# One input tensor on two queues, a shared expert cut 128 + 48, six early units, and one residue on VectorE

## The chip, the cores and the metric

The kernel runs on the 8 cores of one Trainium2 chip. Each core works on 512 tokens of its own and the cores exchange nothing. The time is device microseconds of the slowest core for one execution. The span of a core is the time from its first to its last instruction in one profiled execution.

## What is computed

The reference normalizes the tokens and adds three things: the input, a complex linear recurrence over each sequence of 256 tokens, and a mixture of experts.

```python
xn = _layernorm(x, axis=-1)
x = x + _L0_attn_ref(xn, ...) + _L0_ffn_ref(xn, ...)

# the recurrence
Bu = einsum('hd,btd->bth', B_norm, inputs_c)
h = diag_lambda * h + bu_t                      # per time step
out = einsum('bth,dh->btd', hs, C_complex).real + inputs * D_skip

# the mixture: 64 experts of width 88, 8 chosen per token, and a shared expert of width 176
rw = _route(x, gate_w, gate_bias)               # sigmoid, best 4 of 8 groups, best 8 experts, normalized
expert_out = vmap(lambda g, u, d: silu(x @ g.T) * (x @ u.T) @ d.T)(Wg, Wu, Wd)
out = einsum('eth,te->th', expert_out, rw) + _mlp(x, Sg, Su, Sd)
```

## The kernel before, in words

All experts are computed for all tokens. The hidden width of the 64 experts, 64 x 88, is cut into 44 **units** of 128 hidden rows, and 4 units make a **group** (11 groups). The shared expert's 176 rows are two more units of 88 rows each, so units 0 and 1 are the shared expert and units 2 to 45 the routed ones. A unit `u` is: a gate product and an up product (each a weight tile times the 512 tokens), silu of the gate, times up, times the routing weight, and a down product that accumulates in `p_y`.

A float32 product is done as **three passes**: a number is split in a rounded part (`_hi`, type fp32r) and the residue (`_lo`), and the passes are hi x hi (L914), lo x hi (L915) and hi x lo (L916). The units of some groups (`FULL_GROUPS`) do their down product as one full float32 matmul instead (L950), which the trace shows as two records. For the weights, ScalarE makes the rounded part of a **block** (the gate, up or down tiles of one group; `block_hi`, L554) and GpSimd (POOL) the residue (`block_lo`, L446). Block 3i is the gate block of group i, 3i + 1 its up block, 3i + 2 its down block.

The head is: SyncE issues the loads of the tokens in two halves (L371), of `small` (shared expert, router, bias, columns; L372), of the gate and up blocks of group 0 as one transfer (L373), and then the rest. VectorE takes the statistics of a half (L675), GpSimd the power for the inverse deviation (L416), VectorE normalizes (`x_norm`, L704), TensorE transposes (L906), ScalarE writes `x_hi` (L561), VectorE copies `x_T` and makes `x_lo`. Ahead of and after the transposes TensorE runs dummy products on zeros (`warm`, L894). `first_gate_and_up` is unit 0 by hand, with the router's logits in its middle; its part that starts with the residue of the shared weights is L1010. ScalarE turns the logits to scores (L564), and a chain on VectorE makes the routing weights (L756 to L824), which TensorE transposes (`weight_turn`, L926) and ScalarE scales to `weight_T` (L632).

Since `weight_T` is there late, the first `EARLY` = 5 units run without it: ScalarE writes their silu (L577) and a copy of their up product (`up_out`, L582) to SBUF, GpSimd multiplies them (`pre_product`), and VectorE applies the weights later (`weighted`). From unit `EARLY` on, VectorE multiplies up by the weights out of the bank (`up`, L720) and by silu (`product`, L735). Gate products go to three banks in turn (`GATE_BANK`), up products to three others. A bank is free for the next unit (`wait_bank_free`) when its reader is done: for an early unit's gate bank ScalarE's silu, for a later unit's VectorE's product.

The order on each engine is written out by hand: for unit `u` TensorE does gate, up and then the down products of the units that `DOWN_TRAIL` puts there. `weight_turn` stands between the gate and the up of unit 7. ScalarE's other work hangs on the same unit numbers (`head`, `recurrence`, slots), and GpSimd's too (`between`).

## Time and profile before

| | us |
|---|---|
| median of 3 runs | 119.65 (119.54 to 120.45) |
| the profiled execution's own time | 119.88 |
| span of its slowest core (core 2) | 118.1 |
| spans of the 8 cores | 116.7 to 118.1 |
| TensorE busy, core 2 | 112.4 (95%) |
| GpSimd / VectorE / ScalarE busy, core 2 | 81.3 / 86.9 / 63.6 |

The profile is one execution. Its own time is 1.8 us above its longest span. Matmuls are pipelined: a record of a 128x512 pass lasts about 0.39 us, but the next one starts 0.23 us after it, so the distance between starts is what a pass costs.

### The profile page before, as it was taken

What the parts mean: (1) busy time and instruction counts of PE and PEld (TensorE: products, weight loads), DVE (VectorE), ACT (ScalarE), POOL (GpSimd) and SP (SyncE); (2) the same over time, 40 slices, a digit from 0 to 9 for tenths busy, and PEclk for the clock granted to TensorE, in tenths of its full rate; (3) what the DMA queues carried; (4) which work ended last, traced back from release to release, by engine and by line L of the source; (5) the groups of instructions that cost most, each with busy time, mean ns of one, the idle gap of its engine ahead of it and who ended that gap; (6) DMA issues with size and microseconds to landing.
All of it is one profiled execution on the core that took longest, in us unless ns stands there. A gap on an engine that the chain in (4) does not pass through costs nothing.

```text
span 118.1 us, 1499 instructions; the slowest of 8 cores (116.7 to 118.1 us)
## 1 busy us (share of the span) xinstructions
PE 112.4 (95%) x444; PEld 79.3 (67%) x444; DVE 86.9 (74%) x170; ACT 63.6 (54%) x120; POOL 81.3 (69%) x81
## 2 busy tenths in 40 slices
PE   6999999999999999599999999999999899999990
PEld 2357688566577678388777587876688575788770
DVE  0676994899624679665776899999899579898522
ACT  4038998474153989609837741726763613752100
POOL 4256999999700789997999879870849996553000
PEclk9999999999999999999999999999999999999999
DMA  2999980000250089700000019400034000000002
GB/s 86 124 311 287 330 308 4 0 0 6 29 237 0 0 283 233 289 0 6 0 0 0 0 31 329 176 0 0 6 96 171 0 0 0 0 0 0 0 0 89
DMA packets 2842, 10.12 MB, mean 86 GB/s; under 512 B 315, under 2 KB 1043, under 8 KB 2835
## 3 DMA queue, kind: packets, MB, share of 16 engines
q1 hardware_dynamic: 2835, 10.04, 27.5%
q8 instruction: 3, 0.05, 0.2%
q14 instruction: 4, 0.03, 0.1%
HBM read 9.78 MB, written 0.26 MB: 85 GB/s over the span
## 4 chain that ended last, share of the span: by engine, by line
PE 78%; POOL 11%; issue 4%; DMA 3%; DVE 1%; ACT 1%; SPq 0%; POOLq 0%; DVEq 0%
PE p_y L950 17%; PE p_u L914 8%; PE p_u L916 8%; PE p_u L915 7%; PE p_g L916 6%; PE p_g L915 6%; PE p_g L914 6%; POOL w_lo L446 5%; POOL hid_lo L479 4%; PE p_y L914 3%; PE p_y L916 3%; DMA x_in<-x_tok 3%; PE p_y L915 3%; PE p_s L914 2%; PE p_s L916 2%
## 5 line engine op out<-in xcount | busy, mean ns | idle before, releaser
L446 POOL TENSOR_TENSOR w_lo<-raw_w,w_hi 128x512 fp32r<-128x512 f32 x28 | 37.3, 1349 | 1.7 <-ACT w_hi L554 1.7
L720 DVE TENSOR_TENSOR up_w<-p_u,weight_T 128x512 f32<-128x512 f32 x41 | 28.0, 684 | 14.2 <-PE p_u L916 12.2
L577 ACT ACTIVATE p_g<-p_g 128x512 f32<-128x512 f32 x34 | 19.9, 585 | 22.6 <-PE p_g L916 22.6
L479 POOL TENSOR_TENSOR hid_lo<-hid,hid_hi 128x512 fp32r<-128x512 f32 x13 | 17.1, 1318 | 18.4 <-ACT hid_hi L588 18.4
L950 PE MATMUL p_y<-hid,raw_w 128*128 128x512 f32 x44 | 22.1, 592 | 0.0
L554 ACT CAST w_hi<-raw_w 128x512 fp32r<-128x512 f32 x28 | 17.4, 620 | 5.7 <-DMA raw_w<-routed 5.7
L914 PE MATMUL p_g<-x_hi,w_hi 128*128 128x512 f32 x37 | 20.3, 548 | 0.0
L914 PE MATMUL p_u<-x_hi,w_hi 128*128 128x512 f32 x44 | 17.9, 407 | 1.7 <-POOL w_lo L446 1.7
L735 DVE TENSOR_TENSOR hid<-p_g,up_w 128x512 f32<-128x512 f32 x26 | 17.9, 688 | 1.3 <-DVE up_w L720 0.5
L916 PE MATMUL p_u<-x_lo,w_hi 128*128 128x512 f32 x44 | 17.4, 396 | 0.0
L915 PE MATMUL p_u<-x_hi,w_lo 128*128 128x512 f32 x44 | 17.3, 394 | 0.0
L916 PE MATMUL p_g<-x_lo,w_hi 128*128 128x512 f32 x37 | 14.6, 394 | 0.0
L915 PE MATMUL p_g<-x_hi,w_lo 128*128 128x512 f32 x37 | 14.5, 392 | 0.0
L914 PEld LDWEIGHTS p_u<-x_hi,w_hi 128*128 128x128 f32 x44 | 8.3, 188 | 5.0 <-POOL w_lo L446 3.4
L914 PEld LDWEIGHTS p_g<-x_hi,w_hi 128*128 128x128 f32 x37 | 7.0, 188 | 4.9 <-issue 2.4
L950 PEld LDWEIGHTS p_y<-hid,raw_w 128*128 128x128 f32 x44 | 8.2, 188 | 2.7 <-issue 1.0
L915 PEld LDWEIGHTS p_g<-x_hi,w_lo 128*128 128x128 f32 x37 | 7.0, 189 | 4.3 <-issue 3.4
L916 PEld LDWEIGHTS p_u<-x_lo,w_hi 128*128 128x128 f32 x44 | 8.2, 187 | 2.0
L915 PEld LDWEIGHTS p_u<-x_hi,w_lo 128*128 128x128 f32 x44 | 8.3, 188 | 1.7
L916 PEld LDWEIGHTS p_g<-x_lo,w_hi 128*128 128x128 f32 x37 | 6.9, 187 | 1.6
L914 PE MATMUL p_y<-hid_hi,w_hi 128*128 128x512 f32 x20 | 8.0, 400 | 0.0
L916 PE MATMUL p_y<-hid_lo,w_hi 128*128 128x512 f32 x20 | 7.9, 393 | 0.0
(168 smaller groups left out, 178.6 us busy)
## 6 DMA issues: line engine op xcount, KB each, us to landing
raw_w<-routed SPq DMA_DIRECT2D x10, 768.0 KB, 8.1
raw_w<-routed SPq DMA_DIRECT2D x1, 512.0 KB, 7.1
x_in<-x_tok SPq DMA_DIRECT2D x2, 128.0 KB, 3.2
raw_w<-routed SPq DMA_DIRECT2D x1, 256.0 KB, 8.7
raw_lru<-lru_mats SPq DMA_DIRECT2D x1, 256.0 KB, 8.8
x_res<-x_feat SPq DMA_DIRECT2D x1, 256.0 KB, 12.9
y_feat<-early_up SPq DMA_DIRECT2D x2, 128.0 KB, 1.8
small_in<-small SPq DMA_DIRECT2D x1, 242.0 KB, 5.4
```

The costliest lines, as they stand in the source:

```text
L446: pool.tensor_tensor(block_part(b, 1), raw_block(b), block_part(b, 0).bitcast(F32), ALU.subtract).then_inc(w_lo_ready, 1)
L479: pool.tensor_tensor(hid_parts[1][:, u % RING, :], hid[:, u % RING, :], hid_parts[0][:, u % RING, :].bitcast(F32), ALU.subtract).then_inc( ...
L554: act.copy(block_part(b, 0), raw_block(b)).then_inc(w_hi_ready, 1)
L577: act.activation(early_silus[u][0:rows(u), :] if u < EARLY else gate, gate, ACT.Silu).then_inc(silu_ready, 1)
L720: dve.tensor_tensor(up_w[:, u % UP_RING, :], banks[UP_BANK[u]][:, :], weight_T[:, :], ALU.mult).then_inc(up_ready, 1)
L735: dve.tensor_tensor(hid_place(u), banks[GATE_BANK[u]][:, :], up_w[:, u % UP_RING, :], ALU.mult).then_inc(hid_ready, 1)
L914: pe.matmul(out_, w_hi, m_hi, start=start, stop=False)
L915: pe.matmul(out_, w_lo, m_hi, start=False, stop=False)
L916: return pe.matmul(out_, w_hi, m_lo, start=False, stop=stop)
L950: pe.matmul(p_y[:, :], full_down(u), hid_place(u), start=first, stop=last).then_inc(y_done, 1)
```

## The change

The tokens and `small` become one tensor, `tok_small`. The second half of the tokens is now loaded from ScalarE's queue, as that engine's first instruction. The gate block and the up block of group 0 are two transfers with a semaphore each. The shared expert is cut into 128 and 48 rows: unit 0 has 128, and the gate and up tiles of unit 1 stand side by side (48 columns, a gap of 16, 48 columns) and are one product of three passes into one bank, gate in rows 0 to 47 and up in rows 64 to 111. ScalarE's silu and `up_out` of unit 1 both read that bank. The residue of block 0 moves from GpSimd to VectorE, ahead of the routing chain. ScalarE does the first half of `x_hi` ahead of the shared expert's rounded part. `EARLY` goes from 5 to 6, `weight_turn` from unit 7 to unit 8, the first down products come later, and most of ScalarE's and VectorE's small recurrence steps move by one unit. `rates` on GpSimd goes behind the early products.

```diff
-    EARLY = 5
+    EARLY = 6
-    DOWN_TRAIL = ((7, 7), (10, 6), (11, 5), (15, 4), (40, 5), (U, 4))
+    DOWN_TRAIL = ((11, 7), (12, 6), (13, 5), (15, 4), (40, 5), (U, 4))
...
         def wait_block_lo(eng, b):
-            eng.wait_ge(w_lo_ready, BLOCK_ORDER.index(b) + 1)
+            if b == 0:
+                eng.wait_ge(first_lo_ready, 1)
+            else:
+                eng.wait_ge(w_lo_ready, BLOCK_ORDER.index(b))
...
-        HID_ORDER = [5, 2, 6, 3, 7, 4] + list(range(8, U))
+        HID_ORDER = [6, 2, 7, 3, 8, 4, 9, 5] + list(range(10, U))
...
             elif v in DVE_LO:
                 wait_lo(eng, v)
+            elif v == 1:
+                eng.wait_ge(early_ready, v + 1)
             elif v < EARLY:
                 eng.wait_ge(silu_ready, v + 1)
...
         def _(sp):
-            for h in range(2):
-                sp.dma_start(x_in[:, subs(h), :], x_tok[:, subs(h), :]).then_inc(x_loaded[h], 16)
-            sp.dma_start(small_in[:, :], small).then_inc(small_loaded, 16)
-            sp.dma_start(raw_w[:, 0, 0:2, :].rearrange("p k w -> p (k w)"),
-                         routed[0][:, 0:2].rearrange("p k c m -> p (k c m)")).then_inc(first_loaded, 16)
+            sp.dma_start(x_in[:, subs(0), :].rearrange("p s d -> p (s d)"), tok_small[:, 0:SUB * D // 2]).then_inc(
+                x_loaded[0], 16)
+            sp.dma_start(small_in[:, :], tok_small[:, SUB * D:]).then_inc(small_loaded, 16)
+            for kind in range(2):
+                sp.dma_start(raw_block(kind), routed[0][:, kind].rearrange("p c m -> p (c m)")).then_inc(
+                    first_loaded[kind], 16)
...
-            for b in HEAD_BLOCKS[:4]:
+            for b in HEAD_BLOCKS[1:4]:
                 block_lo(b)
-                if b == 1:
-                    rates()
-            for u in range(EARLY - 1):
+            for u in range(EARLY - 2):
                 pre_product(u)
             for b in HEAD_BLOCKS[4:]:
                 block_lo(b)
-            pre_product(EARLY - 1)
+            for u in range(EARLY - 2, EARLY):
+                pre_product(u)
+            rates()
             powers()
             lru_lo()
...
         def _(act):
+            act.dma_start(x_in[:, subs(1), :].rearrange("p s d -> p (s d)"), tok_small[:, SUB * D // 2:SUB * D]).then_inc(
+                x_loaded[1], 16)
...
-            act.wait_ge(small_loaded, 16)
-            act.copy(shared[0][:, :, :], raw_shared[:, :, :]).then_inc(shared_hi_ready, 1)
             for h in range(2):
                 act.wait_ge(x_turned, h + 1)
                 act.copy(x_hi[:, half(h)], p_x[h][:, 0:HALF_T]).then_inc(x_hi_ready, 1)
+                if h == 0:
+                    act.wait_ge(small_loaded, 16)
+                    act.copy(shared[0][:, :], raw_shared).then_inc(shared_hi_ready, 1)
...
+            wait_block_hi(dve, 0)
+            dve.tensor_tensor(block_part(0, 1), raw_block(0), block_part(0, 0).bitcast(F32),
+                              ALU.subtract).then_inc(first_lo_ready, 1)
...
             def gate_and_up(u):
+                if u == 1:
+                    wait_bank_free(pe, u, GATE_BANK[u])
+                    three_passes(banks[GATE_BANK[u]][0:MIXED, :], unit_weights(u, 0), x_parts, True, True).then_inc(
+                        g_ready, 1)
+                    return
...
-                    if u == RING + 1 and kind == 0:
+                    if u == RING + 2 and kind == 0:
                         weight_turn()
...
-            recurrence = {15: [(turned, "less_a")], 16: [(turned, "less_b")],
+            recurrence = {16: [(turned, "less_a")], 17: [(turned, "less_b")],
```

The first place is TensorE between the end of unit 0 and the up product of unit 2 (`p_g1` and `p_u1` are the banks of unit 1, `p_g2` and `p_u2` those of unit 2). Before:

```order
L914 MATMUL p_g1<-x_hi,shared_hi 88x512
L915 MATMUL p_g1<-x_hi,shared_lo 88x512
L916 MATMUL p_g1<-x_lo,shared_hi 88x512
L914 MATMUL p_u1<-x_hi,shared_hi 88x512
L915 MATMUL p_u1<-x_hi,shared_lo 88x512
L916 MATMUL p_u1<-x_lo,shared_hi 88x512
L914 MATMUL p_g2<-x_hi,w_hi 128x512
```

And now:

```order
L944 MATMUL p_g1<-x_hi,shared_hi 112x512
L945 MATMUL p_g1<-x_hi,shared_lo 112x512
L946 MATMUL p_g1<-x_lo,shared_hi 112x512
L944 MATMUL p_g2<-x_hi,w_hi 128x512
L945 MATMUL p_g2<-x_hi,w_lo 128x512
```

Three of the six passes of unit 1 are gone.

The second place is TensorE around `weight_turn`, which writes `p_s`. Before, from the last gate pass of unit 7 to the first gate pass of unit 8:

```order
L916 MATMUL p_g1<-x_lo,w_hi 128x512
L926 MATMUL p_s<-ident,weight 128x128 x4
L914 MATMUL p_u1<-x_hi,w_hi 128x512
L915 MATMUL p_u1<-x_hi,w_lo 128x512
L916 MATMUL p_u1<-x_lo,w_hi 128x512
L950 MATMUL p_y<-hid,raw_sdown 128x512 x2
L914 MATMUL p_g2<-x_hi,w_hi 128x512
```

And now, from the last gate pass of unit 8 to the first gate pass of unit 9:

```order
L946 MATMUL p_g2<-x_lo,w_hi 128x512
L956 MATMUL p_s<-ident,weight 128x128 x4
L944 MATMUL p_u2<-x_hi,w_hi 128x512
L945 MATMUL p_u2<-x_hi,w_lo 128x512
L946 MATMUL p_u2<-x_lo,w_hi 128x512
L985 MATMUL p_y<-hid,raw_sdown 128x512
L944 MATMUL p_g0<-x_hi,w_hi 128x512
```

Between the turn and the next unit's gate stand an up product and two down products before, an up product and one down product now; the other down product went ahead of the turn.

## Rows read from the trace of the kernel before

**Rows 1.** Spans and granted TensorE clock of the cores.
```profile
core 2: 118.1 us, clock 1.000
...
core 7: 116.7 us, clock 1.000
```

**Rows 2.** The page, part 1: busy us, share of the span, instructions.
```profile
PE 112.4 (95%) x444; PEld 79.3 (67%) x444; DVE 86.9 (74%) x170; ACT 63.6 (54%) x120; POOL 81.3 (69%) x81
```

**Rows 3.** Timeline of core 2, head: start, duration, instruction [idle before <-releaser].
```profile
3.65 0.49 DVE L675 BATCH_NORM_STATS2 stats<-x_in 128x6 f32<-128x128 f32 x2 [2.53 <-DMA x_in<-x_tok]
...
4.62 0.29 DVE L675 BATCH_NORM_STATS2 stats<-x_in 128x6 f32<-128x128 f32 x1 [0.20 <-DMA x_in<-x_tok]
...
9.25 0.62 ACT L554 CAST w_hi<-raw_w 128x512 fp32r<-128x512 f32 x1 [1.17 <-DMA raw_w<-routed]
...
9.30 0.44 PE L1010 MATMUL p_g<-x_hi,shared_lo 128*88 128x512 f32 x1
...
9.78 0.37 ACT L564 ACTIVATE p_s<-p_s 128x256 f32<-128x256 f32 x1
...
9.95 2.56 POOL L446 TENSOR_TENSOR w_lo<-raw_w,w_hi 128x512 fp32r<-128x512 f32 x2 [1.40 <-ACT w_hi L554]
...
10.08 0.60 ACT L554 CAST w_hi<-raw_w 128x512 fp32r<-128x512 f32 x1
...
10.28 0.39 PE L914 MATMUL p_g<-x_hi,shared_hi 128*88 128x512 f32 x1
...
11.67 0.39 PE L914 MATMUL p_g<-x_hi,w_hi 128*128 128x512 f32 x1
...
11.99 0.60 ACT L577 ACTIVATE hid<-p_g 88x512 f32<-88x512 f32 x1
...
12.57 0.51 PE L914 MATMUL p_u<-x_hi,w_hi 128*128 128x512 f32 x1
...
13.96 0.58 ACT L582 COPY early_up<-p_u 88x512 f32<-88x512 f32 x1
...
14.78 0.39 PE L914 MATMUL p_g<-x_hi,w_hi 128*128 128x512 f32 x1
```

**Rows 4.** Timeline of core 7: the first pass of unit 2's up product.
```profile
11.28 0.43 PE L914 MATMUL p_u<-x_hi,w_hi 128*128 128x512 f32 x1
```

**Rows 5.** Timeline of core 6: the part of unit 0 with the residue.
```profile
9.21 0.45 PE L1010 MATMUL p_g<-x_hi,shared_lo 128*88 128x512 f32 x1
```

**Rows 6.** Timeline of core 3: the shared residue and the last transpose.
```profile
6.02 0.99 POOL L456 TENSOR_TENSOR shared_lo<-small_in,shared_hi 128x352 fp32r<-128x352 f32 x1 [0.17 <-ACT shared_hi L557]
...
7.15 0.33 PE L906 MATMUL p_u<-ident,x_norm 128*128 128x128 f32 x1 [0.54 <-DVE x_norm L704]
```

**Rows 7.** Timeline of core 2 around the transposed routing weights.
```profile
18.33 0.69 DVE L824 TENSOR_TENSOR weight<-p_s,sums 128x512 f32<-128x512 f32 x1
...
19.67 0.60 PE L926 MATMUL p_s<-ident,weight 128*128 128x128 f32 x4
20.03 0.48 PE L914 MATMUL p_u<-x_hi,w_hi 128*128 128x512 f32 x1
...
20.80 1.88 PE L950 MATMUL p_y<-hid,raw_sdown 88*128 88x512 f32 x4
...
21.67 0.69 DVE L735 TENSOR_TENSOR hid<-p_g,up_w 128x512 f32<-128x512 f32 x1
...
22.41 0.51 PE L914 MATMUL p_g<-x_hi,w_hi 128*128 128x512 f32 x1
```

**Rows 8.** Timeline of core 2 up to TensorE's longest wait.
```profile
38.96 1.30 POOL L479 TENSOR_TENSOR hid_lo<-hid,hid_hi 128x512 fp32r<-128x512 f32 x1 [6.98 <-ACT hid_hi L588]
...
43.54 1.35 DVE L838 SCALAR_TENSOR_TENSOR angles<-angles 128x256 f32<-128x256 f32 x1
...
44.56 1.50 POOL L446 TENSOR_TENSOR w_lo<-raw_w,w_hi 128x512 fp32r<-128x512 f32 x1
...
48.86 0.50 PE L914 MATMUL p_u<-x_hi,w_hi 128*128 128x512 f32 x1 [1.18 <-POOL w_lo L446]
```

More of the change, by code:

```diff
@@ L53, in after, with build @@
     eng.wait_ge(semaphore, steps.index(name) + 1)
-def build(nc, x_tok, x_feat, small, shared_down, lru_mats, routed, out):
+def build(nc, tok_small, x_feat, shared_down, lru_mats, routed, out):
     D, T = x_feat.shape
@@ L125, in build @@
         route = sb("route", [P, 7 * SUB * E])
-        shared = [sb(f"shared_{h}", [P, 2, SC * SH], F32R) for h in ("hi", "lo")]
-        raw_sdown = sb("raw_sdown", [SH, SC, D])
+        shared = [sb(f"shared_{h}", [P, SHARED_W], F32R) for h in ("hi", "lo")]
+        raw_sdown = sb("raw_sdown", [P, SC, D])
         raw_lru = sb("raw_lru", [P, 4, P])
@@ L194, in build @@
             sem(f"{s}_loaded") for s in ("res", "small", "sdown", "lru"))
-        first_loaded, first_down_loaded = sem("first_loaded"), sem("first_down_loaded")
+        first_loaded, first_down_loaded = [sem(f"first_loaded{k}") for k in range(2)], sem("first_down_loaded")
         raw_loaded = [sem(f"raw_loaded{i}") for i in range(GROUPS)]
@@ L251, in unit_weights @@
                 return [w[:, i % W_RING, kind, c * P:(c + 1) * P] for w in w_parts]
-            return [w[:, kind, u * SH:(u + 1) * SH] for w in shared]
+            if u == 1:
+                return [w[:, 2 * P:SHARED_W] for w in shared]
+            return [w[:, kind * P:(kind + 1) * P] for w in shared]
         def full_down(u):
             if u < SC:
-                return raw_sdown[:, u, :]
+                return raw_sdown[0:rows(u), u, :]
             i, c = divmod(u - SC, GU)
@@ L347, in wait_part_free @@
             i, kind = divmod(b, KINDS)
-            if i >= W_RING:
-                eng.wait_ge(u_ready if kind < 2 else y_done, last_unit(i - W_RING) + 1)
+            if i >= W_RING and kind < 2:
+                wait_upper(eng, last_unit(i - W_RING))
+            elif i >= W_RING:
+                eng.wait_ge(y_done, last_unit(i - W_RING) + 1)
         def hid_place(u):
@@ L580, in up_out @@
             def up_out(u):
-                act.wait_ge(u_ready, u + 1)
-                act.copy(early_ups[u][0:rows(u), :], banks[UP_BANK[u]][0:rows(u), :]).then_inc(early_ready, 1)
+                wait_upper(act, u)
+                source = banks[GATE_BANK[u]][HALF_BANK:MIXED, :] if u == 1 else banks[UP_BANK[u]][:, :]
+                act.copy(early_ups[u][0:rows(u), :], source).then_inc(early_ready, 1)
             def hi(u):
@@ L896, in _ @@
             warm(WARM_UP - 2)
-            first_banks = [p[0][0:SH, :] for p in (p_g, p_u)]
+            first_banks = [p[0][:, :] for p in (p_g, p_u)]
             for bank in first_banks:
-                pe.matmul(bank, zeros[:, 0:SH], zeros[:, :], start=True, stop=False)
+                pe.matmul(bank, zeros[:, 0:P], zeros[:, :], start=True, stop=False)
             pe.wait_ge(ident_ready, 1)
@@ L1064 @@
     bias = np.broadcast_to(np.asarray(L0_ffn_gate_bias), (P, E))
-    small = np.ascontiguousarray(np.concatenate(
-        [shared_up.reshape(P, -1), np.asarray(L0_ffn_gate_w).T, bias, columns, np.zeros((P, 1), np.float32)], axis=1))
+    small = np.concatenate(shared_up + [np.asarray(L0_ffn_gate_w).T, bias, columns, gap[:, :1]], axis=1)
     in_maps = []
@@ L1071 @@
         in_maps.append({
-            "x_tok": np.ascontiguousarray(mine.reshape(sub, P, d).transpose(1, 0, 2)),
+            "tok_small": np.ascontiguousarray(
+                np.concatenate([mine.reshape(sub, P, d).transpose(1, 0, 2).reshape(P, -1), small], axis=1)),
             "x_feat": np.ascontiguousarray(mine.T),
-            "small": small,
             "shared_down": shared_down, "lru_mats": lru_mats, "routed": routed})
```

49 lines of the change are left out of this document (31 added, 18 removed).

## The prediction

> **What bounds the kernel now.** I read the list of cores first: the slowest span is 118.1 us, the fastest 116.7, the clock is full on both [rows 1]. Then the page's busy times: TensorE is busy for 95% of the span [rows 2]. So from the end of the head on, a time change can only come from passes that TensorE no longer does or from places where it waits. Then I looked for those places in the timeline of core 2. There are two worth a number: the up product of unit 2 starts at 12.57 although the gate product before it was issued by 11.67 and takes 0.70, and the up product of unit 18 waits 1.18 us for GpSimd [rows 3, 8]. A third, shorter one near 92 us hangs on GpSimd in the same way, and its surroundings stay as they are.
>
> Last, what makes the cores differ. Span minus the start of unit 2's up product is 118.1 - 12.57 = 105.5 on core 2 and 116.7 - 11.28 = 105.4 on core 7 [rows 1, 3, 4]. After that point all cores do the same in the same time. What the slowest core loses, it loses in the first 12.6 us. There the up product hung on GpSimd, which made both residues of group 0 one after the other (9.95 to 12.51), which hung on the transfer of those weights: ScalarE waited 1.17 us for it and began at 9.25 [rows 3].
>
> I write L for the start of the L1010 product. It is 9.30 on core 2 and 9.21 on core 6 [rows 3, 5]. Up to L TensorE's chain is tokens, statistics, transposes, dummy products, unit 0's first passes and logits; after L nothing of it waits for tokens.
>
> **The passes that go.** The two sets of three passes of unit 1 took 11.67 - 10.28 = 1.39 us, 0.70 each, and three sets with 128-column tiles took 14.78 - 12.57 = 2.21, no more than 0.74 each with a wait's restart in it [rows 3]. A pass streams the same 512 columns whether its tile has 88, 112 or 128 columns. So the larger tiles are free, one set of unit 1 goes, and that is 0.70 us.
>
> **The head, from the loads to L.** On core 2 VectorE idled 0.20 us for the second half of the tokens [rows 3]; that the half is issued without queueing behind the first should end this wait, which takes 0.19 off core 2's L (9.11). Other cores do not show that wait: core 6's L (9.21) stays, so the largest L is about 9.2, and the gain is 0.1. On core 3 GpSimd's shared residue ran from 6.02 for 0.99 us and the last transpose waited 0.54 us for VectorE's normalization, which stood still meanwhile [rows 6]. Now the shared part comes behind the first half of `x_hi`, so this goes. Core 3 ended at 117.7, not the slowest, and the sum gains nothing from it. The Trainium skill ("SBUF — State Buffer", section "Who interferes with whom") says why: VectorE and GpSimd share one pair of SBUF ports and whoever starts first keeps the other out for a whole instruction. By that rule the residue that VectorE now makes from two SBUF operands could collide too; by the rows GpSimd is idle in that stretch, from the end of the shared residue until 9.95, so I add nothing for either.
>
> **From L to the gate of unit 4.** Measured from L: ScalarE's scores start at +0.48 on core 2, but there they stood behind the block that came late; the logits are the 8 products ahead of L, so they can start at about +0.22. The next block's rounding starts 10.08 - 9.78 = 0.30 later, at +0.52. GpSimd's residue starts 9.95 - 9.25 = 0.70 after that and lasts 2.56 / 2 = 1.28: it ends at +2.50 and TensorE can go on at +2.55. TensorE itself is there at 0.98 (rest of unit 0, 10.28 - 9.30) + 0.70 (unit 1) + 0.70 (gate of unit 2) = +2.38. So the change removes the serial residue, and up of unit 2 still waits, 0.17 us. A start after a wait costs 0.11 more (14.78 - 12.57 - 3 x 0.70), so it counts as if it came at L + 2.66; before, at 12.68. The gate block's residue on VectorE, 0.70 us behind its rounding and about 0.7 long, is ready well ahead of L + 1.68.
>
> Then a **new wait**. Silu of unit 0 starts 11.99 - 10.08 = 1.91 after that rounding (a table load is between), at +2.43, and the copy of unit 1's up product ends 13.96 + 0.58 - 11.99 = 2.55 later, at +4.98. Unit 4's gate takes the bank of unit 1. Before it needed unit 1's silu alone, now it needs the copy as well (`v == 1`), since both halves lie in that bank. TensorE would be there at 2.66 + 3 x 0.70 = +4.76; it starts at about +5.03, and with the restart the effective start is L + 5.14. Before it was 14.78. With L = 9.2 this is 14.34: **0.44 gained** all told, where the passes alone would give 0.70.
>
> **The routing weights.** Before, from the start of the turn (19.67) VectorE's first product was ready at 21.67 + 0.69 = 22.36, 2.69 later, and TensorE had an up product and two down products to do and came at 22.41: just covered [rows 7]. The next gate needs the bank that this product frees. Now the turn is one unit later, and `GATE_BANK` again gives the next unit (9) the bank of the first weighted unit (6). Between stand the turn (0.36), an up product (0.77) and one down product (1.73 / 2 = 0.87): 2.00. **TensorE waits 0.75 us, with the restart 0.85.** That the weights are ready earlier or later does not matter: they were done at 18.33 + 0.69 = 19.02 [rows 7], and the turn comes at about 21.3. After that VectorE keeps ahead: a unit costs it three operations of 0.69, 2.1 us at most, and TensorE two sets and a down product, 2.3.
>
> The down products only move: their number and their cost stay. GpSimd's queue holds the same work (one residue out, one product in), but its pauses for ScalarE, which `rates` filled, make it end its head work some 2.4 us later. It then idled 6.98 us until 38.96 [rows 8], and that hides it.
>
> **Unit 18.** From the gate of unit 15 on TensorE's order is unchanged, and so is GpSimd's chain of four steps that starts from it: the wait stays. One thing in it changes: VectorE's step at 43.54 was 1.35 us long beside GpSimd, and held up GpSimd's next (1.50 instead of 1.28, 0.22 more) [rows 8]; a second such step came one unit later. Both move one unit later, and the chain then meets one of them instead of two: 0.2 less. This is between 0 and 0.45.
>
> **The sum.** From unit 4's gate to the end core 2 took 118.1 - 14.78 = 103.3. After: 9.2 + 5.14 + 103.3 + 0.85 - 0.2 = 118.3 against 118.1, **0.2 slower**. The execution's own time is 1.8 above the span, 120.1 against 119.88; that one lies 0.2 above the median of the runs, so the forecast is 119.65 + 0.2 = 119.85 us. The terms' bounds: L 0.3 either way, the two new waits 0.0 to 0.5 and 0.4 to 1.1, unit 18 as above. That gives 119.3 to 120.5 for this case alone.
>
> **Rivals.** *The new waits do not bind.* If the copy of unit 1 is early enough and VectorE's product is hidden, the span is 9.2 + 4.76 + 103.3 - 0.2 = 117.06, and the time 118.6; with 0.3 less L, 118.3. For it: the covers are short by 0.28 and 0.75 us only, and ScalarE could be ahead. Against: both chains are measured step by step, and neither changes inside. If only the second binds, 119.45; if only the first, 119.0.
>
> *The tokens come later.* This is the slower case. The first half of the tokens had the transfer engines for itself; now the second half is asked for at the same moment. If their packets take turns, both land when the second did: on core 2 the statistics began at 3.65 and 4.62 [rows 3], now both at about 4.6. VectorE's work on the first half, done between the two (0.97 less the 0.20 of idle time, 0.8), then comes on top of L, and the time is 119.85 + 0.8 = 120.65. It decides from the point where the first half lands more than 0.2 us later, for that is what the chain has of slack there. For it: the head's transfers are slow, VectorE waited 2.53 us for 128 KB [rows 3]. Against: a half is small, 128 KB. The Trainium skill ("DMA: Bandwidth & Descriptors", section "Issuing engines are not separate DMA queues") says that transfers issued on several engines interleave on the same 16 engines and that only issue time is saved; by this rule this rival gains weight.
>
> *The split load does not bring the up block in time.* If the second of the two transfers lands 1 us after 9.25, the copy of unit 1 ends at 10.25 + 1.91 + 2.55 = 14.71 instead of 14.18, and the time is 119.85 + 0.53 = 120.4. Against: two transfers of the same bytes in the same place of the queue.
>
> **Chances.** Forecast 0.50, no new wait 0.18, one new wait 0.14, tokens later 0.11, split load 0.07. About 1% (1.2 us) is what a measurement of this kernel can tell from no change. Faster by more (below 118.45) needs the first rival with some luck in L: 0.20. Slower by more (above 120.85) needs late tokens beyond their price: 0.11. Within: 0.69. The range takes the first rival's lower end and the slow one's price: 118.3 to 120.8.
>
> **What would show it.** After: one set of passes for unit 1; the up of unit 2 about 2.55 after L; a TensorE wait for ScalarE's copy ahead of unit 4's gate (0.3) and for VectorE's product ahead of unit 9's (0.75); unit 18's wait at 1.0 to 1.2; span minus the gate of unit 4 about 103.9. The forecast is wrong if L moves by more than 0.3 or if either wait is missing.

## The result, and the profile after

The changed kernel took 121.23 us (121.09 to 121.33) against 119.86 (119.54 to 120.45) for the kernel before in the same session: ratio 1.011, interval 1.006 to 1.015. It is 1.4 us slower, where 0.2 was forecast, and outside the forecast's range. The profiled execution took 121.15 us. The first fence is the list of cores, to be set against [rows 1]; the slowest is now core 1.

```profile
core 0: 119.2 us, clock 1.000
core 1: 119.4 us, clock 1.000
...
core 6: 118.4 us, clock 1.000
```

The page's busy line answers to [rows 2]: three TensorE records fewer, and 0.5 us more busy time for them.

```profile
PE 112.9 (95%) x441; PEld 79.2 (66%) x441; DVE 86.8 (73%) x170; ACT 64.4 (54%) x121; POOL 81.6 (68%) x81
```

Next is the timeline of core 1 over the head, in the form of [rows 3]. L944, L945 and L946 are now the three passes, L1045 is the product L1010 of before.

```profile
3.50 0.49 DVE L701 BATCH_NORM_STATS2 stats<-x_in 128x6 f32<-128x128 f32 x2 [2.38 <-DMA x_in<-tok_small]
...
5.35 1.28 DVE L730 TENSOR_SCALAR x_norm<-x_in,mv,rstd 128x128 f32<-128x128 f32 x4 [0.15 <-POOL rstd L439]
...
6.27 0.63 PE L930 MATMUL p_u<-zeros 128*128 128x512 bf16 x1
6.70 0.43 PE L936 MATMUL p_g<-ident,x_norm 128*128 128x128 f32 x2
...
9.41 0.48 PE L1045 MATMUL p_g<-x_hi,shared_lo 128*128 128x512 f32 x1
...
11.95 0.50 PE L944 MATMUL p_u<-x_hi,w_hi 128*128 128x512 f32 x1
...
13.94 0.58 ACT L608 COPY early_up<-p_g 48x512 f32<-48x512 f32 x1
...
14.57 0.50 PE L944 MATMUL p_g<-x_hi,w_hi 128*128 128x512 f32 x1 [0.26 <-ACT early_up L608]
```

L is 9.41, the up product of unit 2 starts 2.54 later, and the gate of unit 4 waits for ScalarE's copy of unit 1. Around the transposed weights, against [rows 7], still core 1. VectorE's product ends at 24.51, and unit 9's gate, which needs the bank that it frees, starts at 24.56:

```profile
21.82 0.60 PE L956 MATMUL p_s<-ident,weight 128*128 128x128 f32 x4
...
22.46 0.60 ACT L658 ACTIVATE weight_T<-p_s 128x512 f32<-128x512 f32 x1 [0.85 <-PE p_s L956]
...
23.05 1.12 PE L985 MATMUL p_y<-hid,raw_sdown 48*128 48x512 f32 x2
...
23.82 0.69 DVE L765 TENSOR_TENSOR hid<-p_g,up_w 128x512 f32<-128x512 f32 x1
...
24.56 0.51 PE L944 MATMUL p_g<-x_hi,w_hi 128*128 128x512 f32 x1 [0.39 <-DVE hid L765]
```

And up to unit 18's wait, against [rows 8]; it is 1.18 us again:

```profile
45.76 1.22 DVE L868 SCALAR_TENSOR_TENSOR angles<-angles 128x256 f32<-128x256 f32 x1
...
46.66 1.48 POOL L502 TENSOR_TENSOR hid_lo<-hid,hid_hi 128x512 fp32r<-128x512 f32 x1
...
48.10 0.41 DVE L868 SCALAR_TENSOR_TENSOR angles<-angles 128x256 f32<-128x256 f32 x1
48.11 1.53 POOL L469 TENSOR_TENSOR w_lo<-raw_w,w_hi 128x512 fp32r<-128x512 f32 x1
...
49.69 0.50 PE L944 MATMUL p_u<-x_hi,w_hi 128*128 128x512 f32 x1 [1.18 <-POOL w_lo L469]
```

**Where the time went.** I took the start of the second pass of every gate and up product in each timeline and subtracted. A stretch between two of them is the same within 0.05 us in all cores of a kernel, so the table needs one number per kernel ("4g" is the gate of unit 4, "2u" the up of unit 2).

| stretch, us | before | after | difference |
|---|---|---|---|
| 4g to 8u | 8.45 | 7.60 | -0.85 |
| 8u to 9u | 2.25 | 3.11 | +0.86 |
| 9u to 14g | 13.66 | 14.59 | +0.93 |
| 14g to 18u | 9.82 | 9.84 | +0.02 |
| 18u to 24u | 12.88 | 12.77 | -0.11 |
| 24u to 37u | 28.25 | 28.46 to 28.52 | +0.23 |
| 37u to 38u | 2.86 | 2.85 | 0 |
| 38u to the second pass of the first `join` product | 18.09 | 18.19 | +0.10 |
| from there to the end | 6.78 to 6.84 | 6.79 to 7.05 | 0 to +0.27 |

The -0.85 of the first line is a down product that moved behind unit 9, and 0.85 of the third line is that same product. What is left is +0.86 at unit 9, and 0.32 us over the other stretches, whose instructions did not change. Up to the gate of unit 4 core 1 is 0.10 ahead of core 2 of before. Core 1 also has the longest end, 7.05 against 6.78 in core 2 of before; the extra time lies behind the issue of the output's store, which ends 2.03 us ahead of the end of the span there and 1.77 ahead of it in core 2 of before. Together: -0.10 + 0.94 + 0.02 - 0.11 + 0.23 + 0.10 + 0.27 = 1.35, against 119.4 - 118.1 = 1.3.

### The profile page after: what moved, and what is told of

Its sections match the earlier page's. It is cut to its first block, busy times and chain, and to the rows that moved or that the text cites. A ratio compares the mean times of both kernels' runs of the same rounds, so it can differ in the third digit from the quotient of the medians.

```text
span 119.4 us, 1495 instructions; the slowest of 8 cores (118.4 to 119.4 us)
## 1 busy us (share of the span) xinstructions
PE 112.9 (95%) x441; PEld 79.2 (66%) x441; DVE 86.8 (73%) x170; ACT 64.4 (54%) x121; POOL 81.6 (68%) x81
## 3 DMA queue, kind: packets, MB, share of 16 engines
HBM read 9.82 MB, written 0.26 MB: 85 GB/s over the span
## 4 chain that ended last, share of the span: by engine, by line
PE 78%; POOL 9%; ACT 6%; issue 3%; DVE 2%; POOLq 0%; DVEq 0%
PE p_y L985 17%; PE p_u L944 7%; PE p_u L946 7%; PE p_u L945 7%; PE p_g L944 6%; PE p_g L945 6%; PE p_g L946 6%; PE p_y L924 5%; POOL w_lo L469 4%; POOL hid_lo L502 3%; PE p_y L945 3%; PE p_y L944 3%; PE p_y L946 3%; PE p_s L945 2%; PE p_s L944 2%
## 5 line engine op out<-in xcount | busy, mean ns | idle before, releaser
L750 DVE TENSOR_TENSOR up_w<-p_u,weight_T 128x512 f32<-128x512 f32 x40 | 27.4, 685 | 16.6 <-PE p_u L946 12.3
L469 POOL TENSOR_TENSOR w_lo<-raw_w,w_hi 128x512 fp32r<-128x512 f32 x27 | 36.3, 1359 | 3.6 <-ACT w_hi L578 3.6
L602 ACT ACTIVATE p_g<-p_g 128x512 f32<-128x512 f32 x33 | 19.2, 585 | 21.2 <-PE p_g L946 21.0
L944 PE MATMUL p_g<-x_hi,w_hi 128*128 128x512 f32 x37 | 20.8, 563 | 0.6 <-DVE hid L765 0.4
L944 PE MATMUL p_u<-x_hi,w_hi 128*128 128x512 f32 x44 | 17.8, 405 | 1.7 <-POOL w_lo L469 1.7
L765 DVE TENSOR_TENSOR hid<-p_g,up_w 128x512 f32<-128x512 f32 x25 | 17.2, 687 | 2.0 <-POOL hid_lo L502 0.7
L946 PE MATMUL p_u<-x_lo,w_hi 128*128 128x512 f32 x44 | 17.5, 397 | 0.0
L945 PE MATMUL p_u<-x_hi,w_lo 128*128 128x512 f32 x44 | 17.4, 395 | 0.0
L945 PE MATMUL p_g<-x_hi,w_lo 128*128 128x512 f32 x37 | 14.6, 396 | 0.0
L946 PE MATMUL p_g<-x_lo,w_hi 128*128 128x512 f32 x37 | 14.6, 395 | 0.0
L944 PEld LDWEIGHTS p_u<-x_hi,w_hi 128*128 128x128 f32 x44 | 8.2, 187 | 4.8 <-POOL w_lo L469 3.0
L944 PEld LDWEIGHTS p_g<-x_hi,w_hi 128*128 128x128 f32 x37 | 7.0, 188 | 6.5 <-issue 3.2
L945 PEld LDWEIGHTS p_g<-x_hi,w_lo 128*128 128x128 f32 x37 | 7.0, 189 | 4.4 <-issue 3.6
L946 PEld LDWEIGHTS p_u<-x_lo,w_hi 128*128 128x128 f32 x44 | 8.3, 189 | 2.0
L945 PEld LDWEIGHTS p_u<-x_hi,w_lo 128*128 128x128 f32 x44 | 8.3, 188 | 1.8
L602 ACT ACTIVATE p_s<-p_s 128x512 f32<-128x512 f32 x7 | 4.1, 582 | 8.5 <-PE p_s L946 8.5
L946 PEld LDWEIGHTS p_g<-x_lo,w_hi 128*128 128x128 f32 x37 | 6.9, 188 | 1.7
L945 PE MATMUL p_y<-hid_hi,w_lo 128*128 128x512 f32 x20 | 7.9, 397 | 0.0
```

The costliest lines, as they stand in the source:

```text
L469: pool.tensor_tensor(block_part(b, 1), raw_block(b), block_part(b, 0).bitcast(F32), ALU.subtract).then_inc(w_lo_ready, 1)
L602: act.activation(early_silus[u][0:rows(u), :] if u < EARLY else gate, gate, ACT.Silu).then_inc(silu_ready, 1)
L750: dve.tensor_tensor(up_w[:, u % UP_RING, :], banks[UP_BANK[u]][:, :], weight_T[:, :], ALU.mult).then_inc(up_ready, 1)
L765: dve.tensor_tensor(hid_place(u), banks[GATE_BANK[u]][:, :], up_w[:, u % UP_RING, :], ALU.mult).then_inc(hid_ready, 1)
L944: pe.matmul(out_, w_hi, m_hi, start=start, stop=False)
L945: pe.matmul(out_, w_lo, m_hi, start=False, stop=False)
```

## The experiments

In most sessions the granted TensorE clock fell to 0.81 for some microseconds, and not equally in every kernel and die, so where it did I compare stretches and cores at the same clock instead of medians (the last section has the rows). "none" in the last column means that the clocks left no ratio to give. after_third is the changed kernel once more, best_again is best once more.

| kernel | median, us | before in that session | ratio (95%) |
|---|---|---|---|
| after_again | 122.90 | 121.61 | 1.011 (1.009 to 1.013) |
| turn7 | 122.87 | 121.61 | none |
| copies_first | 122.41 | 121.61 | 1.006 (1.005 to 1.008) |
| one_queue | 122.72 | 121.61 | none |
| before_again | 121.90 | 121.92 | 1.000 (0.998 to 1.002) |
| lo0_pool | 121.67 | 121.92 | 1.000 (0.995 to 1.004) |
| mended | 122.31 | 121.92 | none |
| mended_one_queue | 122.05 | 121.92 | 1.002 (1.001 to 1.004) |
| same_places | 120.69 | 119.78 at full clock | 1.008 (1.006 to 1.010) |
| before_shifted | lower clock in each run | as above | none |
| turn_and_scale | 120.78 | as above | 1.009 (1.007 to 1.011) |
| all_mended | 119.66 | as above | 0.998 (0.997 to 1.000) |
| rows_128 | 123.68 | 122.73 | none |
| up_block_first | 122.81 | 122.73 | 0.996 (0.991 to 1.000) |
| best / best_again | 122.28 / 122.23 | 122.73 / 122.59 | none |
| after_third | 124.49 | 122.73 | none |
| best_warm10 | 119.62 | 120.08 | 0.996 (0.991 to 1.000) |

### The two new waits

**after_again** is the changed kernel unchanged. 

> The changed kernel once more, as the reference for the others on this chip. Theory A (waits and late tokens): the same places cost the same, TensorE waits 0.26 us ahead of unit 4's gate and about 0.75 ahead of unit 9's, and the time is 1.1% above the kernel before. Theory B (the pace of that one profiled execution): from the up of unit 24 to the up of unit 37 the changed kernel took 28.48 us where the kernel before took 28.25, on all cores; if that belongs to the execution or the chip and not to the kernel, this stretch comes out otherwise here and the ratio falls to about 1.007.

The ratio came out the same, 1.011, on another chip.

**turn7** moves the weights' turn back ahead of unit 7's up product.

```diff
-                    if u == RING + 2 and kind == 0:
+                    if u == RING + 1 and kind == 0:
```

> The changed kernel with the transposed routing weights back between the gate and the up of unit 7. The weights are done at 18.9 us and unit 7's last gate pass is issued at 19.3, so nothing new waits; the first weighted unit is still 6, and two sets of passes, two more for unit 8 and two down products then stand between the turn and unit 9's gate. Theory A: the wait of 0.75 us with its restart goes, 0.85 us faster than the changed kernel. Rival (the wait only moves): VectorE or GpSimd is late elsewhere, unit 18's wait grows by what is gained, 0 to 0.2 us faster.

On the die with the full clock 8u to 9u fell from 3.11 to 2.65, 0.45, and not to 2.25. Where the clock was at 0.81 the gain was 0.16. I blamed the rest on ScalarE, whose scaling of the weights came 1.5 us after the turn; turn_and_scale below tests that.

**copies_first** puts ScalarE's early blocks one unit later, so that its copies come first.

```diff
-            head = {0: [3], 1: [4], 4: [6], 5: [7]}
+            head = {1: [3], 2: [4], 4: [6], 5: [7]}
```

> The changed kernel with ScalarE's rounding of blocks 3 and 4 one unit later, so that the silu and the copy of unit 1 come 0.5 us earlier. Theory A: unit 4's gate no longer waits for the copy (0.26 us and 0.11 of restart), 0.35 us faster than the changed kernel, if the routing weights' chain and unit 9's wait, which hang on the turn, move with TensorE. Rival: GpSimd's residue of block 4 is then done only at about 17.4 us and unit 6's up product, due at about 18, has no slack left: 0 to 0.2 us faster or even slower.

The wait for `early_up` ahead of unit 4's gate is gone: 2u to 4g is 2.10 in all cores instead of 2.62. That is 0.52, not 0.35: the record's 0.26 of idle time counts from the end of the pass ahead, 0.16 behind the point from which the next could have started, and the restart adds 0.11.

**mended** has both edits. 

> The changed kernel with both new waits taken away: the weights' turn stands between gate and up of unit 7 again, and ScalarE copies unit 1's up product ahead of one block earlier. Theory (the two new TensorE waits are the cost): unit 9's wait gone (0.5 with restart), unit 4's gone (0.35), 0.7 to 0.9 us less than the changed kernel, ratio to before about 1.003. Rival (each wait covers another that comes due right behind it, as the turn alone moved back gave nothing in the median): under 0.4 less, ratio 1.006 or more.

Both gains stand side by side, 2u to 4g 2.10 and 8u to 9u 2.67 to 2.71 on the die with the higher clock, and neither is paid back later. There the mean span (clock about 0.99) was 118.7 us, 0.1 above the kernel before in that session (118.6). The changed kernel at such a clock had 119.3, 0.9 above its kernel before (118.4). So the two edits give about 0.8, as far as two sessions can be compared.

**turn_and_scale** is turn7 with ScalarE's scaling behind the silu of unit 6.

```diff
-            recurrence = {7: weight_out, 11: angle, ...
+            recurrence = {6: weight_out, 11: angle, ...
```

> The changed kernel with the turn of the weights between gate and up of unit 7 and ScalarE's scaling of them behind the silu of unit 6, both as in the kernel before. With the turn alone moved back (turn7) the scaling stood behind two silus and two roundings and started 1.5 us after the turn, and unit 9's gate still came 0.40 late. Theory: the last 0.40 goes too, unit 8's up to unit 9's takes 2.25 instead of 3.11, and the kernel is 0.86 us faster than the changed one where the clock is full; the start of unit 4's gate is as in the changed kernel. Rival (VectorE's three operations per unit are the limit there): unit 9's gate still waits 0.3 or more.

The theory fell. The scaling now started at 19.98 and VectorE's product had ended at 22.10, and still 8u to 9u was 2.65 in every core. The rows, of core 0, show what stands between: the start of the 48-row down product, 0.56 behind unit 8's second pass, and a first gate pass 1.05 behind that, with nothing named as its releaser.

```profile
21.41 0.69 DVE L765 TENSOR_TENSOR hid<-p_g,up_w 128x512 f32<-128x512 f32 x1
...
22.06 0.39 PE L945 MATMUL p_u<-x_hi,w_lo 128*128 128x512 f32 x1
...
22.62 1.12 PE L985 MATMUL p_y<-hid,raw_sdown 48*128 48x512 f32 x2
...
23.67 0.50 PE L944 MATMUL p_g<-x_hi,w_hi 128*128 128x512 f32 x1
...
24.01 0.39 PE L945 MATMUL p_g<-x_hi,w_lo 128*128 128x512 f32 x1
```

**rows_128** is turn_and_scale, and makes that down product contract over all 128 rows, with zeros in the 80 rows that carry nothing.

```diff
-                return raw_sdown[0:rows(u), u, :]
+                return raw_sdown[:, u, :]
...
+            dve.memset(early_silus[1], 0.0).then_inc(tail_zeroed, 1)
```

> turn_and_scale, and the down product of unit 1 contracts over all 128 rows of its tiles instead of 48: the 80 rows that carry nothing are zeroed once at the start, so the result stays. With the turn and the scaling back in their old places, unit 9's gate came 2.65 after unit 8's up, not 2.25, although VectorE's product had ended 1.5 us before. Theory (a full float32 product over 48 rows costs 0.40 us more than one over 128, since the pipeline drains ahead of and behind the smaller tile): 2.25 here and 0.40 us less than turn_and_scale. Rival (the gate waits for something in the order of units 8 and 9 that I have not seen): 2.65 stays.

8u to 9u was 2.30 in core 6 and 2.39 in core 7, and 2.62 in the cores whose clock was at 0.81 there (turn7 and mended 3.06 under that clock). In best_warm10, which has this edit and the full clock, it is 2.24 to 2.26 in all eight cores. Its core 1, over the same instructions (L951 is the second pass):

```profile
21.77 0.39 PE L951 MATMUL p_u<-x_hi,w_lo 128*128 128x512 f32 x1
...
22.24 1.02 PE L992 MATMUL p_y<-hid,raw_sdown 128*128 128x512 f32 x2
...
23.33 0.39 PE L951 MATMUL p_g<-x_hi,w_lo 128*128 128x512 f32 x1
```

From second pass to second pass it takes 1.56 us, with 48 rows 1.95. So the 48-row product cost 0.39 more than one over 128 rows.

### Where the operands lie

**before_again** is the kernel before, profiled beside the others. 

> The kernel before itself, profiled on this chip, so that its stages can be set against those of the changed kernels at the same granted clock. Ratio 1.000 within 0.003. If the 0.23 us that the stretch from unit 24 to unit 37 cost more in the profile after belongs to that one execution and not to the change, this profile shows the same length of that stretch as the changed kernels of this call. If it belongs to the change, this one is 0.2 shorter.

24u to 37u was 28.24 or 28.25 in all eight cores, at whatever clock the earlier stretches ran, while every changed kernel up to then had 28.46 to 28.52. The 0.23 belongs to the change, although no instruction in that stretch is another.

**same_places** gives all SBUF tensors but `small_in` and the two parts of the shared weights their old addresses.

```diff
-        small_in = sb("small_in", [P, SHARED_W + 2 * E + 4])
+        sb("gap_small", [P, 484])
...
-        shared = [sb(f"shared_{h}", [P, SHARED_W], F32R) for h in ("hi", "lo")]
+        sb("gap_shared", [P, 2 * 352])
...
+        small_in = sb("small_in", [P, SHARED_W + 2 * E + 4])
+        shared = [sb(f"shared_{h}", [P, SHARED_W], F32R) for h in ("hi", "lo")]
```

> The changed kernel with its SBUF tensors put back to the addresses that they had in the kernel before: the two tensors whose sizes the change altered (small_in and the parts of the shared weights) are allocated last, and gaps of their old sizes stand in their old places. The stretch from the up product of unit 24 to that of unit 37, whose instructions are the same in both kernels, took 28.24 us in every core of the kernel before and 28.46 to 28.52 in every core of all changed kernels so far. Theory (a matmul's rate depends on where its operands lie in SBUF, and the larger tensors moved all later ones by 64 to 192 bytes): 28.25 again here, 12.66 instead of 12.77 ahead of it, 18.08 instead of 18.20 behind it, about 0.5 us less than the changed kernel in all. Rival (the pace belongs to something else that changed, such as the instruction streams or the steps that run beside it on VectorE and ScalarE): 28.5 as before this edit.

**before_shifted** is the reverse, the kernel before with two unused gaps.

```diff
+        sb("gap_small", [P, 16])
         cols = sb("cols", [P, 16])
...
+        sb("gap_shared", [P, 32])
         raw_sdown = sb("raw_sdown", [SH, SC, D])
```

> The kernel before with nothing but two unused gaps in SBUF, 16 numbers behind small_in and 32 ahead of raw_sdown, which put all later tensors where the changed kernel has them. Theory (addresses set the pace): 28.5 instead of 28.24 from unit 24 to unit 37, some 0.4 to 0.5 us slower in all, ratio 1.004. Rival (something else): 28.24, ratio 1.000.

The rows are the second passes of the up products of units 24 and 37, first in core 0 of same_places, then in core 4 of before_shifted:

```profile
62.28 0.39 PE L947 MATMUL p_u<-x_hi,w_lo 128*128 128x512 f32 x1
...
90.53 0.39 PE L947 MATMUL p_u<-x_hi,w_lo 128*128 128x512 f32 x1
```

```profile
61.21 0.39 PE L917 MATMUL p_u<-x_hi,w_lo 128*128 128x512 f32 x1
...
89.72 0.39 PE L917 MATMUL p_u<-x_hi,w_lo 128*128 128x512 f32 x1
```

28.25 and 28.51: the edit of addresses alone moves the pace, in both directions. Over the whole kernel same_places against the changed one saves 0.03 + 0.09 + 0.02 + 0.09 + 0.24 + 0.10 = 0.57 us in the stretches of the table, and the medians, 120.69 and 121.23, differ by 0.54. The medians are of two sessions, and the intervals of the ratios (1.006 to 1.010 and 1.006 to 1.015) overlap, so the proof is the stretches, which agree in all cores. In one session the cores with the full clock have a mean span of 117.5 us in the kernel before and 118.1 in before_shifted; 0.5 of the difference lies in the stretches from unit 4's gate to the `join`.

### The head

**lo0_pool** gives the residue of block 0 back to GpSimd.

```diff
-            wait_block_hi(dve, 0)
-            dve.tensor_tensor(block_part(0, 1), raw_block(0), block_part(0, 0).bitcast(F32), ...
+            wait_block_hi(pool, 0)
+            pool.tensor_tensor(block_part(0, 1), raw_block(0), block_part(0, 0).bitcast(F32), ...
```

> The changed kernel with the residue of block 0 back on GpSimd, ahead of block 1's, and nothing else. The theory that the up product of unit 2 hangs on GpSimd's residue of block 1: it then waits for two residues in a row, 1.28 us more, so that it starts 3.8 after the shared residue's product instead of 2.54. The wait for the copy of unit 1 (0.26) is then hidden, since ScalarE does not depend on it. Net 1.28 - 0.35 = 0.9 us slower than the changed kernel, ratio to before 1.018. Rival: VectorE's share of block 0 delays nothing and gives nothing, because GpSimd is idle in that stretch: then less than 0.3 slower.

My theory fell and the rival held. The up product of unit 2 again started 2.55 after L, and 1g to 2u was 1.64 as in the changed kernel. Core 4 shows why:

```profile
7.60 0.63 ACT L581 CAST w_hi<-raw_w 128x512 fp32r<-128x512 f32 x1
...
8.45 1.29 POOL L489 TENSOR_TENSOR w_lo<-raw_w,w_hi 128x512 fp32r<-128x512 f32 x1
...
9.18 0.37 ACT L592 ACTIVATE p_s<-p_s 128x256 f32<-128x256 f32 x1 [0.95 <-PE p_s L1026]
...
9.46 0.61 ACT L581 CAST w_hi<-raw_w 128x512 fp32r<-128x512 f32 x1
...
10.15 1.30 POOL L469 TENSOR_TENSOR w_lo<-raw_w,w_hi 128x512 fp32r<-128x512 f32 x1 [0.41 <-ACT w_hi L581]
...
11.50 0.51 PE L943 MATMUL p_u<-x_hi,w_hi 128*128 128x512 f32 x1
```

ScalarE rounds the gate block at 7.60, 1.65 earlier than in [rows 3] (0.34 earlier than in core 4 of before, 7.94), and GpSimd has made its residue by 9.74. The second one waits for ScalarE's second rounding, and that for the scores. The engine of the first residue is of no account. (The session's ratio, 1.000, is not the edit's: in 8 of this kernel's 10 runs one die kept the full clock, in nearly all of the other kernels' runs none did.)

**up_block_first** is all_mended (below) with ScalarE's second rounding ahead of the scores.

```diff
+            block_hi(1)
             act.wait_ge(logits_ready, 1)
             act.activation(scores, p_s[:, 0:SUB * E], ACT.Sigmoid).then_inc(scores_ready, 1)
-            block_hi(1)
```

> all_mended, and ScalarE rounds the up block of group 0 ahead of the scores instead of behind them. Theory (unit 2's up product waits 0.25 for GpSimd's residue, which waits for this rounding, which waits for the scores): the wait goes, unit 1's second pass to unit 2's up takes 1.40 instead of 1.64, 0.25 us less than all_mended. The scores come up to 0.4 later, and the chain behind them has over 1 us to spare. Rival (the up block's transfer lands too late for this, or the later scores hold the chain up): no gain or a loss of up to 0.4.

1g to 2u fell from 1.64 to 1.40 in all cores, and the wait is gone. GpSimd's residue was slower for it. In core 4:

```profile
8.75 1.75 POOL L471 TENSOR_TENSOR w_lo<-raw_w,w_hi 128x512 fp32r<-128x512 f32 x1 [0.33 <-ACT w_hi L580]
```

It took 1.75 us instead of 1.29, beside VectorE's residue of the gate block, which ran from 8.67 to 9.35. The Trainium skill ("SBUF — State Buffer", section "Who interferes with whom") says that a VectorE instruction with two SBUF inputs holds up GpSimd's reads; the row agrees, and the delay was covered.

**one_queue** issues both halves of the tokens on SyncE's queue.

```diff
+            sp.dma_start(x_in[:, subs(1), :].rearrange(...), tok_small[:, SUB * D // 2:SUB * D]).then_inc(x_loaded[1], 16)
...
-            act.dma_start(x_in[:, subs(1), :].rearrange(...), tok_small[:, SUB * D // 2:SUB * D]).then_inc(x_loaded[1], 16)
```

> The changed kernel with both halves of the tokens on SyncE's queue again, one after the other, ahead of the small constants. Theory A (two queues make the first half late): VectorE's statistics begin at 2.9 to 3.65 us as before the change instead of 3.3 to 4.1, L is about 0.2 us lower on the slowest core, 0.2 us faster than the changed kernel. Rival (the cold TensorE sets L on the slowest core, or the arrival only scatters from run to run): no difference, or 0.1 slower since all later loads move back by one issue of 0.43 us.

**mended_one_queue** is the same on top of mended. 

> As mended, and both halves of the tokens on SyncE's queue as in the kernel before. Theory (two queues let the first half land 0.5 us later, but the second half sooner, and the largest start of the shared residue's product moves by no more than 0.1 to 0.3): 0 to 0.3 less than mended, ratio 0.999 to 1.004. Rival (late tokens are the main cost, as one of the forecast's cases said, 0.8 us): 0.5 or more less than mended.

The first statistics started at 3.14 us on the mean of these two kernels' 16 cores, at 3.72 on the mean of 120 cores with two queues, and at 3.17 on 24 cores of the kernel before and its shifted form. The half did come 0.55 later with two queues. But L was 9.06 with one queue and 9.08 with two. With two queues (and 13 dummy products) L came 5.26 to 5.28 after the first statistics in 89 of 112 cores, so there it followed the tokens. With one queue it came more than 5.45 after them in 12 of 16 cores: the earlier tokens waited for something else. In core 6 of one_queue, with its first statistics at 3.36, the dummy products ran until 6.70. The Trainium skill's rule that transfers of several engines interleave ("DMA: Bandwidth & Descriptors", section "Issuing engines are not separate DMA queues") agrees with the later half; that it costs no time here is the runs' answer.

**best_warm10** is the kernel best (below), with 10 dummy products instead of 13. 

> The kernel called best with 10 dummy products ahead of the transposes instead of 13. Theory (in the cores that start unit 0's residue product last, these dummy products are what the transposes wait for: in core 1 of the changed kernel they ran 0.43 us apart until 6.70 while the first normalized tile was there at 5.67): the transposes of such cores start up to 0.8 us earlier, the largest start of the residue's product falls from 9.5 to about 9.1, 0.3 to 0.4 us off the slowest core. Rival (the dummy products are what brings TensorE to the full clock: with fewer, the transposes and unit 0 run at the lower one, each product at twice the time): no gain, or a loss of up to 0.5.

In core 1 of the changed kernel the dummy products ran 0.43 apart (the 1.2 GHz level; in core 6, at the 2.4 GHz level, the last ones were 0.22 apart) until 6.70, and the transposes began the moment that they ended, though x_norm was being written since 5.35. With 10 of them the transposes of all cores wait for x_norm, as in core 1:

```profile
4.99 0.63 PE L936 MATMUL p_u<-zeros 128*128 128x512 bf16 x1
6.35 0.49 PE L942 MATMUL p_g<-ident,x_norm 128*128 128x128 f32 x2 [0.72 <-DVE x_norm L736]
```

L is then 5.26 to 5.28 after the first statistics in all eight cores. The largest L was no lower (9.52), since that core's tokens came at 4.24; the mean was 9.03. So neither theory as priced: the dummy products bound L on some cores, and the late tokens on others. Fewer dummy products together with one queue were not tried.

### All together

**all_mended** is turn_and_scale, copies_first and the old addresses. 

> turn_and_scale, ScalarE's copy of unit 1's up product one block earlier, and the old SBUF addresses, together. If the three costs add (0.86 at unit 9, 0.52 at unit 4, 0.5 of pace), it is 1.9 us below the changed kernel, so 0.6 to 0.8 below the kernel before, ratio 0.993 to 0.995. Rival (they cover one another, or the lower clock of some dies eats them): ratio 0.998 or more.

The stretches add up (2u to 4g 2.10, 8u to 9u 2.65, 24u to 37u 28.25), and the mean span of cores at the full clock is 117.4 against 117.5 for the kernel before: level, and 1.6 us under the changed kernel's 119.1 in the first session, another chip. It is not 0.6 to 0.8 below the kernel before, which was expected, since the 0.40 at unit 9 had another cause, as rows_128 showed next.

**best** adds rows_128 and up_block_first. 

> All mends at once: turn and scaling as before, unit 1's copy earlier, old addresses, the down product of unit 1 over 128 rows, the up block ahead of the scores. If the last two add to all_mended (0.40 and 0.25), it is 0.65 below it and 0.7 to 0.9 us below the kernel before: ratio 0.993. Rival: the gains cover one another, or what is saved early is waited for at unit 18: ratio 0.998.

On the die that kept a mean clock of about 0.99 the slowest core took 118.1 us in the mean of the runs, with up_block_first 118.5, with the kernel before 118.9 and with the changed kernel (after_third) 119.6. The repeated run, best_again, gave 118.2 against 118.9 there. Of these three kernels only best_warm10 has a ratio, 0.996 (0.991 to 1.000) where 0.993 was expected of best, at a mean core span of 117.0 against 117.8. This form beats both kernels by what the stretches say, and the interval of the ratio only just leaves out no change. What the 3 dummy products fewer give in time was not measured beside best, as the two ran on different chips.

## Why the prediction was wrong

**Passes, -0.70: right.** Unit 1 is one set of passes, 0.70 long.

**L: too small.** It named 9.2 as the largest; it was 9.41. The step that failed is "that the half is issued without queueing behind the first should end this wait, which takes 0.19 off core 2's L". The wait ended, but the first half came later (first statistics at 3.75 on the mean of the 8 cores, 3.30 before), and the sum took the gain without that cost. In six cores L came 5.27 to 5.28 after the first statistics, the latest of them at 9.38 (core 5). In core 1 it came 5.91 after them: there the dummy products held the transposes up, which the forecast counted among TensorE's chain and never priced.

**Up of unit 2 at L + 2.55: right as a number (2.54), wrong in its credit.** "So the change removes the serial residue": lo0_pool shows that VectorE's share gives nothing. What did change is the landing of the gate block: 7.1 to 7.5 us in all cores, where the joint transfer landed at 7.9 to 9.2. In one_queue, which issues the gate block at the old time, it lands at 6.5 to 7.9. So the transfer in two parts is the likely cause; no run undoes it alone. The forecast also read this wait from the slowest core only. Before, the stretch from L to the up of unit 2 was 3.91, 3.61 and 3.49 in cores 1, 2 and 5 and 3.31 to 3.34 in the other five; now it is 2.88 in all, so five cores gained 0.43 there and not 0.73.

**Gate of unit 4: mechanism right, size small.** It started at L + 5.16 instead of 5.03, and removing the wait gave 0.52, where the forecast's two starts (4.76 and 5.14) make 0.38.

**Unit 9, +0.85: the number held and its parts did not.** Measured +0.86. But "one down product (1.73 / 2 = 0.87)" should have been 1.26 for 48 rows. That the total came out is luck. The wait hid the longer product: VectorE's product set the start either way. Half of the loss is the wait (0.45), the other half comes out only once the wait is gone.

**Unit 18, -0.2: failed in its place.** "The chain then meets one of them instead of two": it still meets two, 1.48 and 1.53 us long. 0.20 came back at unit 22, whose up product had to wait for GpSimd before and no longer does (18u to 24u is 12.68 in same_places against 12.88, all of it between the ups of units 21 and 22: 2.09 against 2.31). In core 2 of before:

```profile
57.41 0.19 PEld L914 LDWEIGHTS p_u<-x_hi,w_hi 128*128 128x128 f32 x1 [0.38 <-POOL w_lo L446]
```

**"After that point all cores do the same in the same time", and so 103.3 from unit 4's gate on unchanged: the step that decided.** Its first half is true. The sum took it to mean that the same instructions take the same time in the other kernel too. They took 0.57 us more, because larger tensors early in SBUF had moved all later ones. It is the largest of the missed terms; without it the median would lie near 120.7, inside the range. Nothing in the trace of before could price this, but the diff showed the new sizes.

The forecast's +0.2, the 0.57, 0.34 more at unit 4's gate (L and the larger wait) and 0.27 of the last transfer make 1.4, against 1.3 in the spans. The rival of late tokens saw the right event (first half 0.55 later) and gave it a price, 0.8, that it did not have. The rival that no new wait binds was wrong on both. The rival of the split load did not come about: in core 1 the up block landed at 8.76, ahead of ScalarE's rounding of it at 9.91.

## What to carry to other kernels

When a change resizes a tensor, look where it sits in the allocation order: allocate such tensors last, or compare one stretch with unchanged instructions before believing any other reason. When a wait is predicted, work out also what TensorE does while it waits; a slow instruction under a wait shows only once the wait is mended. And credit a gain to one edit only after undoing that edit alone.

## What was not expected of the hardware

- **The pace of the matmuls follows the operands' addresses.** Shifting them by 16 and 48 numbers per partition changed nine passes from 2.086 to 2.103 us in the mean of a core, most of it in passes that have a residue of weights (`w_lo`) as their tile: gate products with it went from 0.227 to 0.236 apart. Which operand's address it is, and what stride decides, stays open. The Trainium skill ("SBUF — State Buffer", section "Who interferes with whom") says that TensorE never waits for another engine there. The runs neither bear this out nor contradict it, since the tensors of VectorE and GpSimd were shifted with the others.
- **A full float32 product over 48 rows costs 0.39 us more than one over 128.** Over 88 rows there is no such cost: two of them took 1.73 us, 0.87 each [rows 7]. The Trainium skill ("TensorEngine Tiling (Array Packing)", section "Key Properties") says that a change of tiling mode drains the engine. The rows agree: the pipeline stood before the 48-row product (0.09) and behind it (0.30). That the change of mode is the cause is argued, not shown.
- **The granted clock fell to 0.81 in some executions, for 15 us in one die and 5 to 8 us or not at all in the other.** Core 0 of after_again, in the columns stretch, length, busy time and count of TensorE, of its weight loads, VectorE, ScalarE, GpSimd, then granted clock, DMA share and GB/s:

```profile
15.00:20.00 5.00, 5.00 (x23) 4.04 (x22) 3.39 (x17) 5.00 (x11) 5.00 (x5) 0.98 0.39 137
20.00:25.00 5.00, 4.92 (x16) 2.63 (x16) 1.68 (x3) 3.46 (x7) 5.00 (x5) 0.81 0.00 0
...
30.00:35.00 5.00, 5.00 (x16) 3.23 (x15) 3.79 (x6) 1.22 (x3) 4.24 (x6) 0.83 0.00 0
35.00:40.00 5.00, 5.00 (x18) 3.06 (x18) 2.05 (x4) 1.64 (x4) 0.00 (x0) 1.00 0.46 157
```

  At 0.81 the passes came 0.26 us apart instead of 0.23. From unit 4's gate to unit 14's core 0 took 27.1 us, against 25.3 at the full clock, so 15 us at the lower clock cost 1.8; in the kernel before (before_again, core 4) it was 26.6 against 24.4. The lower clock also hides waits that hang on other engines: turn7's gain was 0.45 at the full clock and 0.16 there. The Trainium skill ("TensorE: Matmul & The Clock Gate", section "Seeing it yourself") tells of a limiter that takes a die to 13/16 once three cores of it run dense matmuls, and holds it while the load lasts. The level agrees; here the clock came back to 1.00 after 15 us with TensorE as busy as before, while in cores 2 and 3 of before_shifted it stayed at 0.81 from 15 us to the end (24u to 37u took 32.56). The executions of the first session never left 1.00.
